# A four-layer network on one core: the transfers of the first attention in another order, a slot between producer and reader, and one layer's weight preparation moved behind the pooled sum

## The chip, the core and the metric

The kernel runs on one core of one Trainium2 chip. A core has five engines that work side by side, each through its own list of instructions: TensorE (PE, matrix products), VectorE (DVE), ScalarE (ACT, functions by table), GpSimd (POOL) and SyncE (SP, which here issues transfers only). They meet at semaphores. Data lies in SBUF (128 partitions) and in PSUM (8 banks, written by PE). The metric is the device time in microseconds of one execution, lower is better; the median of several runs is compared.

## The reference, cut to what matters

64 images of 224x224 become 64 tokens of 64 features each, and then pass four pairs of an attention and a mixture of experts, with a residual around each. The change lies in the first attention and in what is prepared for the third mixture (named L2 in the reference, 2 in the kernel):

```python
u = jnp.einsum('lbe,fe->lbf', emb, w1)
q = jnp.einsum('lbe,fe->lbf', emb, w2)
c = jnp.einsum('lbe,fe->lbf', jnp.cumsum(emb, axis=0), w3) + b3
gate = jax.nn.sigmoid(u[None, :, :, :] + (q + c)[:, None, :, :])
scores = jnp.einsum('tibe,e->tib', gate, w0)          # t and i: 64 images each
...
return jnp.einsum('tib,ibe->tbe', scores * causal, emb)
# the mixture behind it: its router reads the mean over an image's tokens,
# and its loads are a sum over all images
logits = jnp.mean(x, axis=1) @ Wr + br
expected_loads = routing_weights.sum(axis=0) * (N / B)
...
# third mixture: layer norm with a gain and a bias of each expert
xe = xn[None, :, :] * ln_g[:, None, :] + ln_b[:, None, :]
h = jax.nn.gelu(jnp.einsum('end,edh->enh', xe, W1) + b1[:, None, :], approximate=False)
```

Two things follow. The first mixture can start only when the attention of all 64 images is done, since its router needs the sum over all of them: the front (images, tokens, first attention) is a stage of its own, and what it takes is added whole to the rest. And `ln_b @ W1` is a constant, which the kernel adds to `b1` once, before it scales `W1` by `ln_g`.

## The kernel before, in words

**Front.** Eight image transfers of 1.6 MB each (SP, L984, tile `BIG`, three buffers) feed eight token steps `tok`: PE reduces the rows (L632), ACT or DVE copies (L659), PE transposes (L642), DVE copies (L675), PE reduces the columns (L650), DVE copies (L679). Two token steps make a quarter of 16 images. A quarter's `prep` makes tokens from it (PE L689, DVE L737), layer norm (DVE L313, L315, ACT L322, DVE L326, POOL L330 and L331, DVE L350), running sums (PE L698, copied by ACT L723 and DVE L759) and projections (PE L706, L711, copied by ACT L728 and DVE L772).

**Items.** The gates of the first attention are made in 44 pieces, the items: 4 of quarter 0, 8 of quarter 1, 16 each of quarters 2 and 3. Of an item DVE and POOL add `u + (q + c)` (both at L791), ACT applies the sigmoid in place (L817), PE sums with `w0` (L831). Four buffers take turns. When a quarter's items are over, its `attend` follows: DVE masks the scores (L906), PE turns them (L843), ACT copies (L886), PE multiplies with the keys in four rounds (L856), ACT and DVE copy a half each (L876), PE transposes (L864), DVE adds to `H` (L919), layer norm, PE transposes (L871), ACT copies (L896), DVE sums to image means (L928).

**Order.** `front_plan` deals out slots: each step of `tok`, `prep` and `attend` has a slot, each item has one, and every engine runs its part of a slot in the order of the slots. The slots themselves are not times; what an engine waits for are semaphores. Each engine works strictly in order, so an instruction that waits holds up everything behind it on its engine.

**Transfers.** SP's list is `front_sp`: seven images, `keep(0)`, the eighth image, `keep(1)`, 46 transfers of weights of the later layers (`late`, L1012), `keep(2)`, `keep(3)`, and two last weights that lie where the front keeps its own data (L1017). `keep(q)` stores a quarter's tokens to DRAM in 8 pieces (L991), waits until they have landed, loads them in another layout into `H` (L996, 2 pieces), waits for the quarter's layer norm and moves its result into the key layout (L1001, 8 pieces, tile `LNB`). DVE overwrites the token tile of the quarter before only when its store has landed (wait ahead of L737), and the normed tile only when the keys have been moved (wait ahead of L313). ACT issues six small transfers of its own at the start (`early`, L1741), and ACT and DVE wait for all six before they do anything else.

**Preparation for the third mixture.** The thread `setup` runs in the slots of `attend 3`: 16 products with one column each for `ln_b @ W1` (PE L468) between the third and the fourth key round, `wqT` by `wkT` for the second attention (PE L474, ACT L480), and on DVE the addition to `b1` (L486) and seven small scalings (L488, L492). POOL then scales `w1_2` by `ln_g` (L500, 8 instructions).

**Pooled sum.** `pooled_*`: PE multiplies the image means with the router (L384), DVE and ACT take softmaxes, PE sums over images (L387), DVE finds the two best experts in a chain of small instructions that ends in L430, PE spreads the weights (L389), and the steps of the first mixture begin: PE L1034, ACT L1082, DVE L1092, PE L1070, 32 steps in four groups.

## Time and profile before

| what | before |
|---|---|
| median of 3 runs | 935.87 us |
| the 3 runs | 929.22, 935.87, 944.07 us |
| the profiled execution | 940.16 us, of which the profile's span is 938.4 us |
| PE busy | 748.0 us (80%) |
| DVE busy | 560.2 us (60%) |
| ACT busy | 412.0 us (44%) |
| POOL busy | 193.4 us (21%) |
| mean granted clock of TensorE | 0.882 |

Times in the rows are microseconds from the start of the span unless marked ns. In the row of an instruction stand its start, its duration, engine, line, tile written and tile read, and in square brackets how long the engine had been idle before it and what ended that. The names of semaphores and lines are those of the kernel before. The front fills the first quarter of the span: the first mixture's first step is at 238 us.

### The profile page before, as it was taken

How to read it: one execution, taken by the hardware profiler on the slowest of the kernel's cores; microseconds unless marked ns; L12 is line 12 of the kernel's file. 1: busy time of each engine (PE TensorE's matmuls, PEld its weight loads, DVE VectorE, ACT ScalarE, POOL GpSimd, SP SyncE). 2: the span in 40 equal slices, each digit the busy share in tenths (PEclk: the TensorE clock that was granted, in tenths of full speed). 3: DMA queues.
4: the chain of work that ended last, by engine and by line, in shares of the span. 5: the costliest groups of instructions: out<-in, count | busy, mean ns of one | idle time of the engine just before them, and what ended most of it. 6: DMA issues, size and time to landing. Idle time of an engine off the chain costs nothing. (4 is left out here: it accounts for less than half of the span.)

```text
span 938.4 us, 13235 instructions
## 1 busy us (share of the span) xinstructions
PE 748.0 (80%) x5300; PEld 295.2 (31%) x5300; DVE 560.2 (60%) x886; ACT 412.0 (44%) x450; POOL 193.4 (21%) x205
## 2 busy tenths in 40 slices
PE   1649767774688858784898888999899999989993
PEld 0215442343122333333543322333333333322220
DVE  0238648643467786778367687455745756575563
ACT  0026537851344535341333445455464454444451
POOL 1014356735002232102202202000000000202022
PEclk9978957875699977696588999999999999998997
DMA  9664510010000000000000000000000000000000
GB/s 245 201 163 118 156 30 12 1 46 23 1 0 1 1 1 1 1 1 1 2 1 1 1 1 0 2 1 1 1 1 1 1 1 1 12 1 10 2 12 12
DMA packets 19369, 25.01 MB, mean 27 GB/s; under 512 B 14732, under 2 KB 15908, under 8 KB 18156
## 3 DMA queue, kind: packets, MB, share of 16 engines
q1 hardware_dynamic: 18444, 23.48, 9.2%
q8 instruction: 42, 0.69, 0.3%
q10 hardware_dynamic: 864, 0.69, 0.3%
q14 instruction: 19, 0.16, 0.1%
HBM read 21.01 MB, written 2.10 MB: 25 GB/s over the span
## 5 line engine op out<-in xcount | busy, mean ns | idle before, releaser
L1097 DVE TENSOR_TENSOR BIG<-BIG,PS 128x1024 f32<-128x1024 f32 x144 | 175.3, 1217 | 182.1 <-PE PS L1051 106.6
L1082 ACT ACTIVATE BIG<-PS,p_b 128x1024 f32<-128x1024 f32 x176 | 196.2, 1115 | 195.7 <-PE PS L1034 195.3
L1034 PE MATMUL PS<-XM,p_w 64*128 64x512 f32 x704 | 210.2, 670 | 12.3 <-ACT BIG L1082 12.3
L1070 PE MATMUL PS<-BIG,p_w 128*64 128x512 f32 x704 | 195.0, 633 | 8.6 <-DVE BIG L1115 5.4
L330 POOL TENSOR_SCALAR SMALL<-SMALL 128x8 f32<-128x8 f32 x20 | 4.6, 232 | 407.0 <-DVE SMALL L326 406.9
L1034 PEld LDWEIGHTS PS<-XM,p_w 64*128 64x128 f32 x704 | 58.0, 195 | 84.0 <-ACT BIG L1082 47.0
L1070 PEld LDWEIGHTS PS<-BIG,p_w 128*64 128x64 f32 x704 | 35.4, 137 | 136.5 <-issue 80.9
L1092 DVE TENSOR_TENSOR BIG<-BIG,PS 128x1024 f32<-128x1024 f32 x32 | 39.0, 1220 | 30.9 <-ACT BIG L1082 29.6
L1051 PE MATMUL PS<-BIG,p_sel 48*128 48x512 bf16 (+1 forms) x224 | 45.1, 399 | 8.2 <-DVE BIG L1097 8.0
L1051 PEld LDWEIGHTS PS<-BIG,p_sel 48*128 48x128 bf16 (+1 forms) x224 | 10.7, 92 | 103.6 <-issue 60.7
L791 POOL TENSOR_TENSOR BIG<-p_w,WORK 128x768 f32<-128x768 f32 (+2 forms) x22 | 35.6, 1631 | 32.0 <-DVE WORK L772 24.9
L817 ACT ACTIVATE BIG<-BIG 128x2048 f32<-128x2048 f32 (+1 forms) x22 | 37.9, 1749 | 8.3 <-DVE BIG L791 7.3
L817 ACT ACTIVATE XT<-XT 128x2048 f32<-128x2048 f32 (+1 forms) x22 | 38.2, 1751 | 3.9 <-DVE XT L791 2.5
L330 POOL TENSOR_SCALAR LNS<-LNS 128x8 f32<-128x8 f32 x16 | 3.5, 216 | 170.1 <-DVE LNS L326 169.8
L331 POOL TENSOR_TENSOR SMALL<-SMALL,HALFPOW 128x8 f32<-128x8 f32 x20 | 32.8, 1639 | 1.7
L831 PE MATMUL PS<-BIG,p_w 128*32 128x128 f32 (+3 forms) x256 | 28.0, 553 | 6.5 <-ACT BIG L817 6.5
L831 PE MATMUL PS<-XT,p_w 128*32 128x128 f32 (+3 forms) x256 | 25.4, 501 | 7.8 <-ACT XT L817 7.8
L791 DVE TENSOR_TENSOR XT<-p_w,PS 128x1024 f32<-128x1024 f32 (+4 forms) x22 | 29.7, 1357 | 1.9 <-PE PS L831 1.9
L791 POOL TENSOR_TENSOR XT<-p_w,WORK 128x768 f32<-128x768 f32 (+2 forms) x18 | 29.8, 1670 | 1.8 <-PE PS L831 1.8
L632 PE MATMUL PS<-BIG,p_rowmap 112*32 112x448 f32 x128 | 19.6, 745 | 12.3 <-DMA BIG<-in_x 12.3
L642 PE MATMUL PS<-p_I,BIG 128*112 128x128 f32 x32 | 6.5, 340 | 26.4 <-ACT BIG L659 13.9
L331 POOL TENSOR_TENSOR LNS<-LNS,HALFPOW 128x8 f32<-128x8 f32 x16 | 26.3, 1645 | 1.3
(282 smaller groups left out, 1037.6 us busy)
## 6 DMA issues: line engine op xcount, KB each, us to landing
BIG<-in_x SPq DMA_DIRECT2D x8, 1568.0 KB, 9.3
p_w<-in_w SPq DMA_DIRECT2D x2, 1024.0 KB, 5.0
p_w<-in_w SPq DMA_DIRECT2D x3, 512.0 KB, 3.5
h_scratch<-XA SPq DMA_DIRECT2D x32, 32.0 KB, 4.4
H<-h_scratch SPq DMA_DIRECT2D x8, 128.0 KB, 2.8
LNB<-XA SPq DMA_DIRECT2D x32, 32.0 KB, 2.0
out<-H SPq DMA_DIRECT2D x8, 128.0 KB, 2.5
p_w<-in_w SPq DMA_DIRECT2D x2, 256.0 KB
```

What stands on the lines that cost most here:

```text
L330: pool_chain.link(p, nc.gpsimd.tensor_scalar(stat(st, 3, g), stat(st, 2, g), 1.0 / D, EPS, ALU.mult, ALU.add))
L331: nc.gpsimd.tensor_tensor(stat(st, 3, g), stat(st, 3, g), HALFPOW[:, 0:8], ALU.pow).then_inc(S["rstd"], 1)
L632: ins = nc.tensor.matmul(PS[32 * g:32 * g + 32, b, 0:448], w["rowmap"][:, c, :], IMG[0:112, u % 3, 2 * g:2 * g + 2, c, :], start=c == 0, s ...
L791: return tensor_tensor(gate_view(x)[:, first:first + n], u, c, ALU.add)
L817: nc.scalar.activation(GATE[x % 4][:, 0:n], GATE[x % 4][:, 0:n], ACT.Sigmoid).then_inc(s_gate, 1)
L831: ins = nc.tensor.matmul(PS[32 * g:32 * g + 32, q % 2, 0:8 * ni].rearrange("p (t i) -> p t i", t=8), w["w0"][:, k, :], gate[:, p - first + ...
L1034: ins = nc.tensor.matmul(PS[:, ZB + b, :], w[f"w1_{n}"][r, c * P:(c + 1) * P], XM[r, g * 512:(g + 1) * 512], start=True, stop=True)
L1051: ins = nc.tensor.matmul(PS[:, BB + b, :], w[f"sel_{n}"][rows(n, b), e * P:(e + 1) * P], WT3[rows(n, b), g * 512:(g + 1) * 512], start=Tru ...
L1070: ins = nc.tensor.matmul(PS[64 * b:64 * b + 64, YB, :], w[f"w2_{n}"][:, c, :], HW[:, k % 2, b * 512:(b + 1) * 512], start=n == 0 and c == ...
L1082: nc.scalar.activation(HB[:, k % 2, :], z, GELU[n], bias=w[f"b1_{n}"][:, c:c + 1]).then_inc(s_hact, 1)
L1092: nc.vector.tensor_tensor(HW[:, k % 2, :].rearrange("p (i t) -> p i t", t=NT), HB[:, k % 2, :].rearrange("p (i t) -> p i t", t=NT), image_ ...
L1097: nc.vector.tensor_tensor(HW[:, k % 2, :], HB[:, k % 2, :], spread_w, ALU.mult).then_inc(s_scaled, 1)
```

## The change

Five edits, all in the front and around its end.

1. **SP's order.** `keep` is split into `store(q)` and `keys(q)`. The order is now six images, `store(0)`, image 6, `keys(0)`, image 7, `store` and `keys` of quarters 1, 2 and 3, then the 46 late weights, then the last two. Inside `keys` the keys are moved first, and the wait for the stores and the loads of `H` come behind.
2. **Start.** ACT and DVE no longer wait for all six early transfers; PE's own wait for them, ahead of its first use, stays.
3. **Slots.** `prep` takes 9 slot steps in place of 7 and `attend` 12 in place of 10: a step that reads what another engine made in the step before now stands a step later. The first item stands in slot 17 (it was 15), the plan has 77 slots (it was 74).
4. **The two halves of the attended rows** have a semaphore each, and DVE's half (L876) no longer waits for ACT's.
5. **`setup`** is no thread any more: PE's part follows L387, ACT's stands before the first mixture, DVE's behind the pooled sum, POOL's behind `pool_prepares`.

```diff
         def pooled_pe(pe):
+            pe.wait_ge(s_late, 16 * n_late)
             pe.wait_ge(s_mean, NQ)
...
             nc.tensor.matmul(PS[0:64, 0, 0:8], w["ones64"][:, 0:64], RT[0:64, 0, 0, :], start=True, stop=True).then_inc(s_load, 1)
+            setup_pe(pe)
             pe.wait_ge(s_imgw, 1)
...
         def setup_pe(pe):
-            yield 1
             pe.wait_ge(s_late, 16 * n_late)
-            b = ring.claim(pe, ("b1", 0, 0))
             for c in range(16):
-                ins = nc.tensor.matmul(PS[:, b, c:c + 1], w["w1_2"][0:64, c * P:(c + 1) * P], w["lnb"][0:64, c // 2:c // 2 + 1],
+                ins = nc.tensor.matmul(PS[:, 3, c:c + 1], w["w1_2"][0:64, c * P:(c + 1) * P], w["lnb"][0:64, c // 2:c // 2 + 1],
                                        start=True, stop=True)
...
-                        "prep": [(0, "f", 1, 1), (4, "xic", 2, 5), (5, "u", 1, 6), (5, "q", 1, 99)],
-                        "attend": [(0, "st", 1, 1), (1, "at", 2, 5), (5, "h", 1, 6), (9, "xm", 1, 10)],
...
+                        "prep": [(0, "f", 1, 1), (4, "xic", 2, 6), (6, "u", 1, 8), (6, "q", 1, 99)],
+                        "attend": [(0, "st", 1, 1), (1, "at", 2, 6), (6, "h", 1, 7), (10, "xm", 1, 12)]}
+        FRONT_LENGTH = {"tok": 3, "prep": 9, "attend": 12}
...
         def attend_dve(v, q):
-            yield 5
-            ring.wait_filled(v, ("at", 0, q))
+            yield 6
+            v.wait_ge(s_att[1], q + 1)
             if q >= 1:
                 ring.wait_filled(v, ("h", 0, q - 1))
-            v.wait_ge(s_at0, q + 1)
-            att_copy(v, nc.vector.tensor_copy, q, 1).then_inc(ring.drain(("at", 0, q)), 1)
+            att_copy(v, nc.vector.tensor_copy, q, 1).then_inc(s_at1, 1)
...
-            for u in range(7):
+            for u in range(6):
                 image(u)
-            keep(0)
+            store(0)
+            image(6)
+            keys(0)
             image(7)
-            keep(1)
+            for q in range(1, NQ):
+                store(q)
+                keys(q)
             for name in late:
                 sp.dma_start(w[name][:], a[name]).then_inc(s_late, 16)
-            keep(2)
-            keep(3)
...
         @block_.scalar
-            s.wait_ge(s_early, 16 * n_early)
             front_act(s)
             pooled_act(s)
             s.wait_ge(s_late, 16 * n_late)
+            setup_act(s)
             blocks_act(s)
...
         @block_.vector
-            v.wait_ge(s_early, 16 * n_early)
             front_dve(v)
             pooled_dve(v)
+            setup_dve(v)
             blocks_dve(v)
```

**SP, from the first image on.** `in_x` are images, `h_scratch` the stored tokens, `LNB` the keys, `p_II` the first of the late weights. Before:

```order
L984 DMA BIG<-in_x 112x3584 x3
L984 DMA BIG<-in_x 112x3584 [waits rows_reduced] x4
L991 DMA h_scratch<-XA 16x512 [waits tokens_in_h0]
L991 DMA h_scratch<-XA 16x512 x7
L996 DMA H<-h_scratch 64x8x64 [waits h0_stored]
L996 DMA H<-h_scratch 64x8x64
L1001 DMA LNB<-XA 16x512 [waits ln0_out]
L1001 DMA LNB<-XA 16x512 x7
L984 DMA BIG<-in_x 112x3584 [waits rows_reduced]
```

After:

```order
L978 DMA BIG<-in_x 112x3584 x3
L978 DMA BIG<-in_x 112x3584 [waits rows_reduced] x3
L985 DMA h_scratch<-XA 16x512 [waits tokens_in_h0]
L985 DMA h_scratch<-XA 16x512 x7
L978 DMA BIG<-in_x 112x3584 [waits rows_reduced]
L993 DMA LNB<-XA 16x512 [waits ln0_out]
L993 DMA LNB<-XA 16x512 x7
L998 DMA H<-h_scratch 64x8x64 [waits h0_stored]
L998 DMA H<-h_scratch 64x8x64
L978 DMA BIG<-in_x 112x3584 [waits rows_reduced]
```

The store of quarter 0 now stands ahead of image 6, its keys directly behind image 6, and no wait for the store stands ahead of the keys.

**DVE, around the layer norm of quarter 1 and the first gate addition** (the addition is the instruction that writes `BIG` from `p_w1_3`). Before:

```order
L766 COPY CARRY<-WORK 64x64 [waits sums_in_xc]
L772 COPY WORK<-PS 128x512 [waits projected]
L737 TENSOR_TENSOR XA<-PS,p_tokb 128x512 [waits h0_stored,tokens_done]
L313 TENSOR_REDUCE LNS<-XA 128x8 [waits token_rows_turned,keys_moved,tokens_in_h0]
L315 SCALAR_TENSOR_TENSOR XA<-LNS,XA 128x512 [waits ln0_sum]
L791 TENSOR_TENSOR BIG<-p_w1_3,PS 128x1280 [waits projected,keys_copied]
L326 TENSOR_REDUCE LNS<-LNB 128x8 [waits ln0_squared]
```

After:

```order
L729 TENSOR_TENSOR XA<-PS,p_tokb 128x512 [waits h0_stored,tokens_done]
L314 TENSOR_REDUCE LNS<-XA 128x8 [waits token_rows_turned,keys_moved,tokens_in_h0]
L316 SCALAR_TENSOR_TENSOR XA<-LNS,XA 128x512 [waits ln0_sum]
L758 COPY CARRY<-WORK 64x64 [waits sums_in_xc]
L764 COPY WORK<-PS 128x512 [waits projected]
L327 TENSOR_REDUCE LNS<-LNB 128x8 [waits ln0_squared]
L651 COPY BIG<-PS 128x448 [waits rows_transposed,rows_reduced]
L667 COPY XM<-PS 112x512 [waits maps_done,rows_transposed]
L783 TENSOR_TENSOR BIG<-p_w1_3,PS 128x1280 [waits projected,keys_copied]
```

Between the instruction that waits for the keys and the first gate addition stood one other instruction, now there stand six.

**PE, from the last key rounds to the first step of the first mixture.** Before:

```order
L856 MATMUL PS<-LNB 64x16 x47
L468 MATMUL PS<-p_lnb,p_w1_2 128x1 [waits bank4_drained,late_params_loaded]
L468 MATMUL PS<-p_lnb,p_w1_2 128x1 x15
L856 MATMUL PS<-LNB 64x16 x16
L474 MATMUL PS<-p_wkT,p_wqT 64x64 [waits bank6_drained]
L474 MATMUL PS<-p_wkT,p_wqT 64x64
L864 MATMUL PS<-p_I,p_w2_3 128x64 [waits bank2_drained,bank3_drained]
```

After:

```order
L389 MATMUL PS<-BIG,p_ones64 64x8 [waits pooled_probs]
L470 MATMUL PS<-p_lnb,p_w1_2 128x1 [waits late_params_loaded]
L470 MATMUL PS<-p_lnb,p_w1_2 128x1 x15
L474 MATMUL PS<-p_wkT,p_wqT 64x64 x2
L392 MATMUL PS<-BIG,p_ones64 128x512 [waits image_weights]
L1032 MATMUL PS<-XM,p_w1_0 128x512 [waits bank2_drained]
```

The 18 products stood inside the last attention step; they now stand between the sum over images and the product that waits for DVE's chain.

**ACT, at the first mixture.** Before:

```order
L397 ACTIVATE RV<-RV 64x1 [waits pooled_gap]
L1082 ACT_TABLE_LOAD [waits expert_up]
L1082 ACTIVATE BIG<-PS,p_b1_0 128x1024 [waits late_params_loaded]
L1082 ACTIVATE BIG<-PS,p_b1_0 128x1024 [waits expert_up]
L1082 ACTIVATE BIG<-PS,p_b1_0 128x1024 [waits expert_scaled,expert_up] x11
```

After:

```order
L400 ACTIVATE RV<-RV 64x1 [waits pooled_gap]
L479 ACTIVATE AW<-PS 128x64 [waits query_key_product,late_params_loaded]
L1080 ACT_TABLE_LOAD
L1080 ACTIVATE BIG<-PS,p_b1_0 128x1024 [waits expert_up] x2
L1080 ACTIVATE BIG<-PS,p_b1_0 128x1024 [waits expert_scaled,expert_up] x11
```

The load of the function table stood behind the wait for the first product and now stands ahead of it.

## Rows read from the trace of the kernel before

**Rows 1.** ACT in order of time: start, duration, instruction, idle before it

```profile
15.61 1.28 ACT L659 ACT_TABLE_LOAD   x1 [15.61 <-PE PS L632]
27.48 0.53 ACT L659 COPY BIG<-PS 128x448 f32<-128x448 f32 x1 [10.58 <-DMA p_w<-in_w]
...
69.13 3.89 ACT L817 ACTIVATE BIG<-BIG 128x2048 f32<-128x2048 f32 x2
...
106.86 1.90 ACT L817 ACTIVATE XT<-XT 128x2048 f32<-128x2048 f32 x1
...
123.76 1.49 ACT L817 ACTIVATE BIG<-BIG 128x1536 f32<-128x1536 f32 x1 [0.83 <-DVE BIG L791]
...
140.89 0.58 ACT L876 COPY p_w<-PS 64x512 f32<-64x512 f32 x1 [6.35 <-PE PS L856]
...
164.23 3.70 ACT L817 ACTIVATE BIG<-BIG 128x2048 f32<-128x2048 f32 x2
```

**Rows 2.** DVE in order of time, same columns

```profile
65.75 0.69 DVE L313 TENSOR_REDUCE LNS<-XA 128x8 f32<-128x512 f32 x1 [7.18 <-DMA LNB<-XA]
...
67.08 1.48 DVE L791 TENSOR_TENSOR BIG<-p_w,PS 128x1280 f32<-128x1280 f32 x1
...
120.86 0.69 DVE L313 TENSOR_REDUCE LNS<-XA 128x8 f32<-128x512 f32 x1 [7.08 <-DMA LNB<-XA]
```

**Rows 3.** SP's issues in order of time: start, time they took, line, count

```profile
59.22 5.05 SPq L1001 DMA_DIRECT2D LNB<-XA  x8
...
81.35 0.58 SPq L1012 DMA_DIRECT2D p_II<-in_II  x1
...
106.73 5.02 SPq L991 DMA_DIRECT2D h_scratch<-XA  x8
```

**Rows 4.** Line 984's issues at 2.6 to 3.1, then at 15.6: issue and landing

```profile
L984 SPq DMA_DIRECT2D BIG<-in_x x2: 428/428/428, 2.6 to 3.1; - x2
DMA to landing us min/median/max: 15.7/18.7/21.8
...
L984 SPq DMA_DIRECT2D BIG<-in_x x1: 312/312/312, 15.6 to 15.6; - x1
DMA to landing us min/median/max: 14.7/14.7/14.7
```

**Rows 5.** Line 991's landings: issued at 48.4 to 51.8, then at 119.5 to 122.9

```profile
DMA to landing us min/median/max: 5.9/6.6/7.6
...
DMA to landing us min/median/max: 1.7/1.7/1.8
```

**Rows 6.** PE in order of time, in the items of quarter 2

```profile
130.92 1.51 PE L831 MATMUL PS<-BIG,p_w 128*32 128x384 f32 x8
132.36 1.89 PE L856 MATMUL PS<-LNB 32*64 32x16 f32 x32
...
151.52 0.85 PE L831 MATMUL PS<-XT,p_w 128*32 128x384 f32 x8
```

**Rows 7.** Windows: PE, PEld, DVE, ACT, POOL busy, granted clock, DMA share, GB/s

```profile
128.00:132.00 4.00, 4.00 (x48) 2.70 (x44) 2.18 (x3) 3.10 (x4) 4.00 (x4) 0.50 0.00 0
...
208.00:212.00 4.00, 4.00 (x33) 3.96 (x32) 0.00 (x0) 0.00 (x0) 0.00 (x0) 0.50 0.00 0
```

**Rows 8.** PE in order of time, from the last key rounds on

```profile
208.85 6.98 PE L468 MATMUL PS<-p_lnb,p_w 64*128 64x1 f32 x32
...
238.19 1.22 PE L389 MATMUL PS<-BIG,p_ones 64*128 64x512 f32 x1 [6.01 <-DVE BIG L430]
...
244.52 2.08 PE L1034 MATMUL PS<-XM,p_w 64*128 64x512 f32 x4 [2.56 <-ACT BIG L1082]
...
257.03 1.13 PE L1034 MATMUL PS<-XM,p_w 64*128 64x512 f32 x4 [0.21 <-ACT BIG L1082]
```

**Rows 9.** DVE's half of the attended rows, and ACT's first table of the mixture

```profile
218.48 0.68 DVE L876 COPY p_w<-PS 64x512 f32<-64x512 f32 x1 [2.37 <-ACT p_w L876]
...
242.06 1.28 ACT L1082 ACT_TABLE_LOAD   x1 [6.00 <-remote]
```

More of the change, by code:

```diff
@@ L551, in front_plan @@
             free = {b: -1 for b in FRONT_RING}
[L552 removed]
+            waiting = [("tok", u) for u in range(UN)] + [("prep", q) for q in range(NQ)] + [("attend", q) for q in range(NQ)]
             going, t, x = [], 0, 0
@@ L1753, in _ @@
             pool_prepares(p)
+            setup_pool(p)
             blocks_pool(p)
```

107 lines of the change are left out of this document (51 added, 56 removed), and 1 row of the table FRONT_CLAIMS.

## The prediction

> **What bounds the kernel now.** I read the chain of waits on the page first; it says nothing of the front, so I took the front engine by engine in order of time, and asked at each long gap of ACT and DVE what ended it. The items need ACT: a sigmoid of 2048 columns takes 1.9 us, one of 1536 takes 1.5 [rows 1]. 44 of them are about 75 us, yet the front ends at 238 us. The gaps are these.
>
> 1. ACT copies the first image rows at 27.48, though it could at 15.6. It first loads its table, then waits for the last early transfer, the one for `w0` [rows 1].
> 2. DVE stands 7.18 us until 65.75, until the keys of quarter 0 have been moved [rows 2]; that order waits on SP behind the store and the load of the tokens, and begins only at 59.22 [rows 3].
> 3. The last sigmoid of quarter 1 starts at 106.86, the first of quarter 2 at 123.76 [rows 1]. Between them quarter 3's store leaves SP only at 106.73, because the late weights occupy it from 81.35 [rows 3]; DVE waits for the keys until 120.86 [rows 2].
> 4. Quarter 2's sigmoids last from 123.76 to 164.23, 40.5 us [rows 1] for 16 x 1.5 = 24 us of work. In it ACT waits 6.35 us for the key rounds [rows 1]. TensorE is at 1.2 GHz there (granted 0.50) and busy without a pause [rows 7]: an item and a key round take 1.51 + 1.89 = 3.4 us [rows 6].
> 5. After the last item everything is serial. PE's 16 products L468 take 6.98 us between the key rounds [rows 8].
>
> **The change, part by part.**
>
> *Start.* ACT's copy may begin at 15.6, 11.9 us earlier [rows 1]. PE's own wait for the early transfers stands behind the rows of image 2. Image 2 lands at 3.1 + 21.8 = 24.9 [rows 4], its rows follow, and `w0` is there at 27.5: no new wait. Cover for this is image 1, which lands at 2.6 + 15.7 = 18.3 [rows 4], just when it would be wanted. So the tokens of quarter 0 come about 11.8 us sooner.
>
> *Keys of quarter 0: what is late next.* SP can now issue them at about 37, but in its queue transfers follow each other: stores issued behind an image took 5.9 to 7.6 us to land, without one 1.7 [rows 5]. Image 3 lands at 15.6 + 14.7 = 30.3, images 2 and 3 are 5.4 us apart [rows 4]. With 5.4 to 5.8 us for each of images 4, 5 and 6, and 1.3 to 2 us for the stores and again for the keys, the keys are there at 49 to 52. I take 50 instead of 65.75: -15.7 us. SP's other waits are covered by this queue.
>
> *First item.* DVE now does six instructions, not one, between that reduction and the first gate addition. Before, the addition came 1.3 us behind it (67.08 against 65.75 [rows 2]). At some 0.7 us for each 512 columns and one turn to PE for the transposes I estimate 5.5 us. This is the price of the later slot, and it goes by this row alone: -15.7 + 4.2 = about -11.5 at the first sigmoid, 57.6 instead of 69.13 [rows 1].
>
> *Quarters 0 and 1.* The same work with steps in another order. DVE has more copies ahead of a gate addition in quarter 0, and it now does the layer norm of quarter 3 before quarter 1's last item; I allow 3.5 us. Bounds: 0 (the readers no longer arrive early) and 7 (one slip of the length seen at the keys [rows 2]). The last sigmoid of quarter 1 then starts at about 98.9, -8.
>
> *Between quarters 1 and 2.* The gap of 123.76 - 106.86 = 16.9 us [rows 1] shrinks to a sigmoid and a wait of one or two us, 3.5 us: -13.4. SP has nothing else to do now; the keys of quarter 2 are issued about 5 us after its layer norm and land in 2 us, ahead of DVE. The late weights, 46 issues in 106.73 - 81.35 = 25.4 us [rows 3], now follow quarter 3 at about 109 and are all issued by 135; the first reader is the router behind 190. Without that cover of 55 us a wait would be paid one for one. Sum here: -8 - 13.4 = about -21.5.
>
> *Quarter 2.* TensorE fell to 1.2 GHz in the idle time before quarter 2. That idle time goes. At the higher level an item takes 0.85 instead of 1.51 [rows 6]; a key round at the same ratio 1.06 instead of 1.89. Five pairs cost 17 us and would cost 9.6, and ACT, at 1.5 each, is again the slower one. I take -6. Bounds: 0, if TensorE is at 1.2 GHz anyway, and -10, if the later slot also hides the handovers. Quarter 3 I leave as it is.
>
> *Tail.* L468 leaves the chain: -7.0 [rows 8]; the two products L474, which ran beside the last key products, give perhaps 0.2. DVE's half copy no longer follows ACT's: -0.7 [rows 9]. DVE's seven small scalings also leave; unpriced, under 1 us. Behind the sum over images PE sat idle for 6.01 us before L389 [rows 8]. Into that go L468 with 6.98 and L474 at the same 6.98 / 16 = 0.44 for each product, 0.9: +1.9. ACT's table load of 1.28 us stood behind the first product, at 242.06 [rows 9], and now runs ahead of it: -1.3. POOL's 8 scalings go into time in which it idles. Sum: -7.0 - 0.2 - 0.7 + 1.9 - 1.3 = -7.3, with the scalings about -8.
>
> *A rule against a row.* In 208 to 212 TensorE was busy for 4.00 of 4.00 us, with narrow products, and the granted clock stayed at 0.50 [rows 7]. So I expect L468 in its new place to leave the clock alone, and the first steps of the mixture to run at 1.2 GHz as before. The Trainium skill, TensorE: Matmul & The Clock Gate, section What's actually happening, says that sustained activity releases the throttle, whatever is issued. By the rule the setup products would bring TensorE to 2.4 GHz for the mixture's first steps; by the row they bring nothing.
>
> *Sum.* -21.5 - 6 - 8 = -35.5. The profiled execution took 940.16 us, so 904.7; it lies 4.3 us above the median of 935.87, and counted from the median the sum gives 900.4. I say **902**. Behind the front nothing is changed but the place in time.
>
> **The rivals.**
>
> *Quarter 2 gains nothing* (chance 0.17). TensorE stays low, or the longer `attend` costs what the clock gives. For it: it was at 0.50 while busy [rows 7]. Against: the idle time that came before is gone. -35.5 + 6 = -29.5, and with the full 7 us in quarters 0 and 1, -26: 906 to 911.
>
> *Images come more slowly* (0.07). Each image behind the stores may take 7.6 us and not 5.6, since the stores landed up to 7.6 late [rows 5]: +6 us at the keys, 908.
>
> *The mixture starts at 2.4 GHz* (0.10). This is the place of the rule above. The first product group takes 2.08 us low and 1.13 high [rows 8]. With four of them, and one saving of the same size for the down products, 5 x 0.95 = 4.7 us more: 897.
>
> *The transfers were not what bound it* (0.05). DVE and ACT reach quarter 2 no more than 10 us sooner, since the longer slots hold back quarters 0 and 1 as well. Against: at 65.75 and 120.86 the profile names the transfers as what ended the wait [rows 2]. -10 - 8 = -18: 918 to 922.
>
> *Slower* (0.02). TensorE stays at 1.2 GHz in the first mixture. A step of the mixture needs two product groups, about 0.95 us each dearer when low [rows 8], 1.9 a step. From 35.5 / 1.9 = 19 steps on the gain is spent, and with all 32 steps the time is 904.7 + 61 = 965. For it: a product group is still low at 244.52. Against: at 257.03 it is high [rows 8]; it rose once products of 512 columns followed each other, and these are unchanged.
>
> **How the numbers follow.** Forecast 0.59, with its own range 892 to 912; the rivals 0.17, 0.07, 0.10, 0.05 and 0.02. The median is of few runs, which lay 15 us apart before. The range 888 to 916 takes in the first three rivals. Faster by over 2% (about what a measurement of this kernel can tell from no change) means below 917: 0.59 + 0.17 + 0.07 + 0.10 = 0.93, less 0.02 for the tails, and a little of the fourth rival; I say 0.92. Within 2%: 0.06. Slower: 0.02.
>
> **What would show it right or wrong.** Start: ACT's first copy at 15.6, the second image's rows at 18 to 19. Keys: DVE's reduction of quarter 1 at 49 to 52, still with a wait for the keys. First sigmoid at 57 to 58. First sigmoid of quarter 2 at 101 to 104, with no wait for a transfer ahead of it. Granted clock near 1.0 in quarter 2, and the quarter over in 34 to 35 us. Last item to the first step of the mixture 8 us shorter; L468 in a stretch with the clock at 0.50; the table load ahead of the first product. The forecast is wrong if the layer norms of quarters 1 and 3 still wait for transfers for long, if the quarters 0 and 1 grow by more than 7 us, or if TensorE's clock in the first mixture is not what it was.

## The result, and the profile after

The change made the kernel faster: 910.88 us median of 4 runs (905.2 to 914.5) against 933.88 us median of 4 runs of before, a ratio of 0.972 [0.9675, 0.9765]. In a second series on another chip (experiment 1) the same kernel had 905.21 against 937.54 us, 0.9696 [0.9644, 0.9748]. The forecast was 902 us with a range of 888 to 916; the sign and the range held. The forecast gain was 35.5 us; the medians of the two series give 23.0 and 32.3, the ratios 26 and 28.5. The ratios leave out every execution more than 1.5% above the fastest of its kernel (three of six in experiments 3 and 9, two in 6 and 11, one in 10 and one of seven in 12), and the profiles of experiments 3 and 12 are of such executions, so that their times are not compared.

| what | before | after |
|---|---|---|
| profiled execution | 940.16 us | 909.49 us |
| span of the profile | 938.4 us | 907.8 us |
| first sigmoid of quarter 0 | 69.13 | 59.74 |
| last sigmoid of quarter 1 starts | 106.86 | 107.55 |
| first sigmoid of quarter 2 | 123.76 | 109.60 |
| first step of the mixture (ACT) | 243.4 | 210.30 |
| from there to the end | 695.0 | 697.5 |
| granted clock, mean | 0.882 | 0.891 |

So the front gave 33.1 us and the rest took 2.5 back; together the 30.6 us between the spans. Lines below are those of the kernel after (L809 is the sigmoid, L783 the gate addition, L823 the product with `w0`, L848 the key rounds, L314 the reduction of a layer norm, L470 the bias products, L1032 and L1080 the mixture's first product and its activation).

ACT in order of time, the answer to [rows 1]:

```profile
15.63 0.53 ACT L651 COPY BIG<-PS 128x448 f32<-128x448 f32 x1 [10.70 <-PE PS L624]
...
59.74 1.91 ACT L809 ACTIVATE BIG<-BIG 128x2048 f32<-128x2048 f32 x1
61.93 1.91 ACT L809 ACTIVATE BIG<-BIG 128x2048 f32<-128x2048 f32 x1 [0.28 <-DVE BIG L783]
64.15 1.00 ACT L715 COPY WORK<-PS 64x1024 f32<-64x1024 f32 x1 [0.31 <-PE PS L690]
68.51 1.91 ACT L809 ACTIVATE XT<-XT 128x2048 f32<-128x2048 f32 x1 [3.36 <-DVE XT L783]
72.01 1.91 ACT L809 ACTIVATE XT<-XT 128x2048 f32<-128x2048 f32 x1 [1.59 <-DVE XT L783]
...
91.27 1.91 ACT L809 ACTIVATE XT<-XT 128x2048 f32<-128x2048 f32 x1 [4.70 <-DVE XT L783]
...
107.55 1.91 ACT L809 ACTIVATE XT<-XT 128x2048 f32<-128x2048 f32 x1 [0.50 <-DVE XT L783]
109.60 1.48 ACT L809 ACTIVATE BIG<-BIG 128x1536 f32<-128x1536 f32 x1
...
143.75 3.70 ACT L809 ACTIVATE BIG<-BIG 128x2048 f32<-128x2048 f32 x2
```

The start is where it was forecast, quarter 2 follows quarter 1 at once and lasts 34.15 us (143.75 - 109.60) in place of 40.47. But between the first sigmoid and the last of quarter 1 lie 47.8 us, where before it was 37.7: ACT waits for DVE's additions again and again.

DVE in order of time, the answer to [rows 2]; the second piece is what stands ahead of quarter 1's last addition:

```profile
51.81 0.69 DVE L314 TENSOR_REDUCE LNS<-XA 128x8 f32<-128x512 f32 x1 [2.87 <-DMA LNB<-XA]
...
102.20 0.69 DVE L729 TENSOR_TENSOR XA<-PS,p_tokb 128x512 f32<-128x512 f32 x1
102.92 0.69 DVE L314 TENSOR_REDUCE LNS<-XA 128x8 f32<-128x512 f32 x1
103.64 0.69 DVE L316 SCALAR_TENSOR_TENSOR XA<-LNS,XA 128x512 f32<-128x512 f32 x1
104.25 0.68 DVE L913 TENSOR_TENSOR H<-H,PS 128x512 f32<-128x512 f32 x1
104.97 0.69 DVE L314 TENSOR_REDUCE LNS<-H 128x8 f32<-128x512 f32 x1
105.69 0.69 DVE L316 SCALAR_TENSOR_TENSOR XA<-LNS,H 128x512 f32<-128x512 f32 x1
106.30 1.21 DVE L783 TENSOR_TENSOR XT<-p_w,PS 128x1024 f32<-128x1024 f32 x1
```

The wait for quarter 0's keys ends at 51.81 in place of 65.75; the wait of 7.08 us ahead of quarter 3's layer norm is gone (102.92, no bracket). PE in order of time behind the last items, the answer to [rows 8], and ACT's table for the mixture, the answer to [rows 9]:

```profile
181.62 4.38 PE L848 MATMUL PS<-LNB 64*64 64x16 f32 x128 [0.69 <-ACT LNB L881]
...
199.15 6.98 PE L470 MATMUL PS<-p_lnb,p_w 64*128 64x1 f32 x32
...
211.46 2.08 PE L1032 MATMUL PS<-XM,p_w 64*128 64x512 f32 x4 [1.22 <-ACT BIG L1080]
```

```profile
206.88 1.28 ACT L1080 ACT_TABLE_LOAD   x1
```

Windows (columns as in [rows 7]; the granted clock is the number behind POOL's count, 1.00 for 2.4 GHz and 0.50 for 1.2 GHz): the first third of quarter 2, and the bias products in their new place.

```profile
112.00:124.00 12.00, 11.58 (x188) 6.80 (x182) 9.65 (x11) 9.45 (x9) 9.58 (x7) 0.95 0.33 68
...
200.00:204.00 4.00, 4.00 (x20) 4.00 (x20) 3.10 (x21) 0.41 (x2) 0.00 (x0) 0.50 0.03 6
```

### The profile page after: what moved, and what is told of

Its sections match the earlier page's. It is cut to its first block, busy times and chain, and to the rows that moved or that the text cites. A ratio compares the mean times of both kernels' runs of the same rounds, so it can differ in the third digit from the quotient of the medians.

```text
span 907.8 us, 13232 instructions
## 1 busy us (share of the span) xinstructions
PE 747.8 (82%) x5300; PEld 292.5 (32%) x5300; DVE 562.8 (62%) x886; ACT 411.5 (45%) x450; POOL 194.8 (21%) x205
## 4 chain that ended last, share of the span: by engine, by line
PE 34%; DVE 10%; issue 3%; ACT 2%; POOL 1%; POOLq 0%; DVEq 0%; ACTq 0%
PE PS L1068 11%; PE PS L1032 11%; DVE BIG L1095 3%; PE PS L1049 3%; PE PS L1559 2%; PE PS L1588 2%; PE PS L1548 1%; PE PS L1537 1%; ACT BIG L1080 1%; PE PS L1064 1%; PE PS L1178 1%; DVE BIG L1116 1%; PE PS L1595 1%; PE PS L1102 1%; DVE BIG L1487 0%
## 5 line engine op out<-in xcount | busy, mean ns | idle before, releaser
L1080 ACT ACTIVATE BIG<-PS,p_b 128x1024 f32<-128x1024 f32 x176 | 196.2, 1115 | 198.5 <-PE PS L1032 196.0
L1032 PE MATMUL PS<-XM,p_w 64*128 64x512 f32 x704 | 210.7, 671 | 10.7 <-ACT BIG L1080 10.7
L1032 PEld LDWEIGHTS PS<-XM,p_w 64*128 64x128 f32 x704 | 58.2, 196 | 82.8 <-ACT BIG L1080 45.8
L1068 PEld LDWEIGHTS PS<-BIG,p_w 128*64 128x64 f32 x704 | 35.6, 138 | 136.9 <-issue 84.8
L809 ACT ACTIVATE XT<-XT 128x2048 f32<-128x2048 f32 (+1 forms) x22 | 38.2, 1751 | 12.1 <-DVE XT L783 10.2
L783 POOL TENSOR_TENSOR BIG<-p_w,WORK 128x768 f32<-128x768 f32 (+2 forms) x22 | 36.9, 1692 | 24.1 <-ACT p_w L720 11.4
L809 ACT ACTIVATE BIG<-BIG 128x2048 f32<-128x2048 f32 (+1 forms) x22 | 38.2, 1752 | 7.4 <-DVE BIG L783 4.3
L823 PE MATMUL PS<-BIG,p_w 128*32 128x128 f32 (+3 forms) x256 | 24.8, 492 | 11.1 <-ACT BIG L809 11.0
L823 PE MATMUL PS<-XT,p_w 128*32 128x128 f32 (+3 forms) x256 | 24.7, 491 | 9.8 <-ACT XT L809 9.6
L624 PE MATMUL PS<-BIG,p_rowmap 112*32 112x448 f32 x128 | 21.0, 794 | 12.8 <-DMA BIG<-in_x 12.8
L783 DVE TENSOR_TENSOR XT<-p_w,PS 128x1024 f32<-128x1024 f32 (+4 forms) x22 | 29.4, 1357 | 2.5 <-PE PS L823 2.4
L783 POOL TENSOR_TENSOR XT<-p_w,WORK 128x768 f32<-128x768 f32 (+2 forms) x18 | 29.9, 1667 | 4.0 <-PE PS L823 4.0
L783 DVE TENSOR_TENSOR BIG<-p_w,PS 128x1024 f32<-128x1024 f32 (+3 forms) x22 | 25.7, 1186 | 0.3 <-PE PS L823 0.2
```

Of the source, the lines that this page charges most:

```text
L624: ins = nc.tensor.matmul(PS[32 * g:32 * g + 32, b, 0:448], w["rowmap"][:, c, :], IMG[0:112, u % 3, 2 * g:2 * g + 2, c, :], start=c == 0, s ...
L783: return tensor_tensor(gate_view(x)[:, first:first + n], u, c, ALU.add)
L809: nc.scalar.activation(GATE[x % 4][:, 0:n], GATE[x % 4][:, 0:n], ACT.Sigmoid).then_inc(s_gate, 1)
L823: ins = nc.tensor.matmul(PS[32 * g:32 * g + 32, q % 2, 0:8 * ni].rearrange("p (t i) -> p t i", t=8), w["w0"][:, k, :], gate[:, p - first + ...
L1032: ins = nc.tensor.matmul(PS[:, ZB + b, :], w[f"w1_{n}"][r, c * P:(c + 1) * P], XM[r, g * 512:(g + 1) * 512], start=True, stop=True)
L1068: ins = nc.tensor.matmul(PS[64 * b:64 * b + 64, YB, :], w[f"w2_{n}"][:, c, :], HW[:, k % 2, b * 512:(b + 1) * 512], start=n == 0 and c == ...
```

## The experiments

Twelve kernels ran, in four groups; each is compared with the kernel before on its own chip. The table gives that ratio, and the profile's time of the first mixture step. A difference of 0.01 in the ratio is 9.4 us, since the kernel before took 936 us in the first group. A difference of two ratios is known to 6 to 9 us either way, if their two intervals are taken as independent: where an effect below is smaller than that, the ratios do not show it, and only single profiles speak for it.

| | kernel | ratio, 95% interval | first step |
|---|---|---|---|
| 1 | changed kernel | 0.9696 [0.9644, 0.9748] | 207.7 |
| 2 | 1 with the old slots | 0.9652 [0.9607, 0.9698] | 203.3 |
| 3 | 1 with SP's old order | 0.9813 [0.9737, 0.9889] | 230.7 |
| 4 | 1 with `setup` in attend 3 | 0.9822 [0.9755, 0.9888] | 221.0 |
| 5 | 1, old slots in `prep` alone | 0.9663 [0.9596, 0.9729] | 200.0 |
| 6 | 1, old slots in `attend` alone | 0.9750 [0.9678, 0.9821] | 216.9 |
| 7 | 3 with the late weights last | 0.9777 [0.9727, 0.9827] | 216.3 |
| 8 | 1 with the early waits back | 0.9800 [0.9749, 0.9851] | 218.2 |
| 9 | 1, attends two slots later | 0.9623 [0.9569, 0.9678] | 206.2 |
| 10 | 5 with wide products in the tail | 0.9701 [0.9655, 0.9747] | 203.5 |
| 11 | 5 with the bias products in quarter 3 | 0.9656 [0.9611, 0.9700] | 209.7 |
| 12 | 5 with gate additions ahead | 0.9613 [0.9572, 0.9654] | 221.2 |

### 1 to 4: one part undone at a time

The first is the changed kernel itself, without an edit.

> The changed kernel once more, as the base for the three beside it, and with a second trace. If the shortfall of the median (23 us gained, 35.5 forecast) is noise of single executions, the ratio to the kernel before moves by up to 1% from the 0.972 measured, and the front (from the start to ACT's first step of the first mixture, 210.3 us in the first trace) moves with it by up to 5 us. If the shortfall is a fixed cost of the change, the ratio is 0.972 within 0.3%, and the last sigmoid of quarter 1 starts at 107 to 108 again.

It ran as in the first series: the ratio moved by 0.0024, first step at 207.7 in place of 210.3, the rest 697.6. The last sigmoid of quarter 1 starts at 105.0, since the keys came 2.7 us sooner; from the first sigmoid to it are 47.9 us again. So the shortfall is for the most part a fixed cost.

```diff
-        FRONT_LENGTH = {"tok": 3, "prep": 9, "attend": 12}
+        FRONT_LENGTH = {"tok": 3, "prep": 7, "attend": 10}
```

(with the steps of both threads numbered as before)

> The changed kernel with the slot plan of before (prep 7, attend 10 steps, the first item in slot 15); all other edits stay. Theory A: the slots cost what was missing in quarters 0 and 1, since on DVE copies that wait for PE now stand ahead of gate additions. Then the last sigmoid of quarter 1 starts 5 to 9 us sooner (about 100), and the whole is 4 to 8 us faster than the changed kernel, unless quarter 2 loses what the slots gave there. Theory B: the missing time is TensorE at 1.2 GHz in 82 to 89 us, which has nothing to do with slots. Then quarters 0 and 1 take as long as in the changed kernel, within 2 us, wherever the clock falls in the same way. Theory C: the later slots pay in quarter 2 (34 us against 40): without them quarter 2 takes 38 to 40 us.

The slots seem to cost time: 0.0044 in the ratio, 4.1 us, which the ratios can't tell from nothing. The profiles say where. From the reduction of quarter 1 to the end of quarter 1's last sigmoid the changed kernel takes 57.8 us (49.11 to 106.9), this one 42.7 (52.07 to 94.8). Behind it the changed kernel starts quarter 2 at once, this one after 4.9 us, and its quarter 2 takes 35.4 us where the other takes 34.3. So 15 us are lost, most of them come back, and the net is 4 to 8. The last sigmoid of quarter 1 starts 12.1 us sooner, more than the 5 to 9 of theory A. Quarter 2 is short without the slots too: its gain is not theirs, and theory C falls. Theory B has a share, as experiment 4 shows.

```diff
-            store(0)
-            image(6)
-            keys(0)
-            image(7)
-            for q in range(1, NQ):
-                store(q)
-                keys(q)
+            keep(0)
+            image(7)
+            keep(1)
             for name in late:
...
+            keep(2)
+            keep(3)
```

> The changed kernel with the order of transfers of before (seven images, then store, load and keys of a quarter together, the late weights ahead of quarters 2 and 3). Forecast by the working of the prediction: DVE's reduction of quarter 1 waits for the keys until about 60 instead of 52, the reduction of quarter 3 until 115 or more, so 18 to 24 us slower than the changed kernel and a gain of only 3 to 8 us over the kernel before. Rival (the transfers did not bind): within 5 us of the changed kernel.

The order is worth 0.0117, 11.0 us, give or take 9. That is less than the 18 to 24 forecast; the medians of all six executions are 20.2 us apart (its own ran from 913.7 to 931.8 us), so its size stays uncertain.

```diff
-            setup_pe(pe)
...
+        FRONT_LENGTH = {"tok": 3, "prep": 9, "attend": 12, "setup": 5}
```

> The changed kernel with the preparation of the third mixture back inside the last attention step, as before (PE, ACT, DVE and POOL parts). By the prediction: 7 us more between the key rounds and 1 us more at DVE, 0.6 us less ahead of the image weights (1.9 of wait less, 1.3 of table load more): 7 to 8 us slower than the changed kernel. The tail measured 10.4 us shorter and not 8; if the rest comes from TensorE staying at 2.4 GHz in the key rounds, the 128 products of the key rounds take 6 us here and not 4.4, and it is 9 to 11 us slower.

The move is worth 0.0126, 11.8 us, where 9 to 11 were said for the case that the key rounds slow down as well. From quarter 3's end to the mixture's first step it takes 43.2 us here, 32.4 in the changed kernel. PE in order of time in this kernel (L859 is the key round, L471 the bias products):

```profile
181.57 4.54 PE L859 MATMUL PS<-LNB 64*64 64x16 f32 x96 [0.69 <-ACT LNB L892]
186.04 6.98 PE L471 MATMUL PS<-p_lnb,p_w 64*128 64x1 f32 x32
192.95 1.78 PE L859 MATMUL PS<-LNB 64*64 64x16 f32 x29
```

13.2 us stand where the changed kernel has 4.38: the bias products take not only their own 6.98 us with them. Without them the fourth key round runs through at the speed of the first, and all 128 products take less than the 96 here.

This kernel shows one thing more, which is not about the tail. Its slots in quarters 0 and 1 are those of the changed kernel, and yet its quarter 1 takes 25.8 us from the first sigmoid to the end of the last, where the changed kernel takes 28.9; TensorE was granted 0.98 in it, there 0.83. PE in order of time, behind the same pauses of 0.95 and 0.44 us, in the changed kernel (L823 products with `w0`, L848 a key round, L624 the reduction of the rows):

```profile
82.52 1.93 PE L823 MATMUL PS<-BIG,p_w 128*32 128x256 f32 x16
84.38 1.89 PE L848 MATMUL PS<-LNB 16*64 16x16 f32 x32
86.20 3.21 PE L624 MATMUL PS<-BIG,p_rowmap 112*32 112x448 f32 x16
```

and in experiment 4 (L834, L859 and L635 are the same three):

```profile
84.80 1.07 PE L834 MATMUL PS<-BIG,p_w 128*32 128x256 f32 x16
85.80 1.11 PE L859 MATMUL PS<-LNB 16*64 16x16 f32 x32
86.83 1.71 PE L635 MATMUL PS<-BIG,p_rowmap 112*32 112x448 f32 x16
```

The three are 3.1 us longer at 1.2 GHz, which is the whole difference of the two quarters. So of what the changed kernel loses in quarter 1, 3.1 us are TensorE's clock; why it fell in one kernel and not in the other is open.

### 5 and 6: which half of the slots

```diff
-        FRONT_LENGTH = {"tok": 3, "prep": 9, "attend": 12}
+        FRONT_LENGTH = {"tok": 3, "prep": 7, "attend": 12}
```

> The changed kernel with the slot between producer and reader taken out of the preparation of a quarter alone (length 7 in place of 9, the first item of a quarter two slots earlier); the attention's own slots stay as in the changed kernel. From the runs so far, the slot edit as a whole costs 15.1 us from the reduction of quarter 1 to the last item of quarter 1 (57.8 against 42.7 us) and gives 7.4 us back later. Theory A: the cost comes from the preparation, whose later slots delay the first items and put the instructions of preparation q+1 behind the items of q; then this kernel is like the one with all old slots, 902 us, and quarter 1 ends about 43 to 46 us after its reduction. Theory B: the cost comes from the attention's longer length, which pushes two quarters' work onto the same slots; then it stays at 905 us, with 55 us or more from that reduction to the end of quarter 1.

```diff
-        FRONT_LENGTH = {"tok": 3, "prep": 9, "attend": 12}
+        FRONT_LENGTH = {"tok": 3, "prep": 9, "attend": 10}
```

> The changed kernel with the slot taken out of the attention alone (length 10 in place of 12); the preparation keeps its slots (length 9). Theory A (the preparation's slots cost quarters 0 and 1): quarter 1 ends about 55 to 58 us after its reduction as in the changed kernel, the time 904 to 907 us. Theory B (the attention's slots cost it): about 43 to 48 us, and 900 to 903 us. In both the start stays as in the changed kernel, with ScalarE's first copy at 15.7 us.

Theory A holds in the profiles. With the old `prep` quarter 1 ends 43.0 us after its reduction, with the old `attend` 55.0. The slots in `prep` cost; those in `attend` seem to give 3 to 4 us: from the reduction of quarter 1 to the mixture's first step it is 158.6 us with them against 161.5 with the new `prep`, and 147.3 against 151.3 with the old one. The ratios show neither (0.9696 against 0.9750; 0.9663 against 0.9652), and with a median of 914.8 us experiment 6 missed the 904 to 907 us of theory A; 6.3 us of its later first step are keys that came later. ACT in experiment 5, to be laid beside ACT after:

```profile
56.11 3.89 ACT L809 ACTIVATE BIG<-BIG 128x2048 f32<-128x2048 f32 x2
60.08 1.91 ACT L809 ACTIVATE XT<-XT 128x2048 f32<-128x2048 f32 x1
63.75 1.01 ACT L715 COPY WORK<-PS 64x1024 f32<-64x1024 f32 x1 [1.76 <-PE PS L690]
```

Its reduction was at 52.72, so the first sigmoid comes 3.4 us behind it, after the change 7.9 (51.81, 59.74). Three items of quarter 0 are done ahead of the copy L715, after the change two are, and the third waits 3.36 us for DVE, the fourth 1.59. Quarter 0 takes 10.5 us against 14.2. In quarter 1 it is 23.3 against 28.9 (25.8 in experiment 4, where the clock stayed high), and TensorE has 2.4 GHz throughout, where the changed kernel shows 0.86:

```profile
72.00:96.00 24.00, 22.38 (x400) 13.11 (x390) 20.26 (x25) 18.17 (x13) 12.01 (x10) 1.00 0.15 35
```

```profile
80.00:107.00 27.00, 23.24 (x350) 12.88 (x348) 21.16 (x25) 16.48 (x13) 12.53 (x9) 0.86 0.13 29
```

(the first window is of experiment 5, the second of after.) Experiment 5 then waits 5.3 us between quarters 1 and 2, and it starts the mixture at 200.0.

### 7 and 8: the transfers and the start by themselves

```diff
-            store(0)
-            image(6)
-            keys(0)
-            image(7)
-            for q in range(1, NQ):
-                store(q)
-                keys(q)
+            keep(0)
+            image(7)
+            keep(1)
+            keep(2)
+            keep(3)
             for name in late:
```

> The changed kernel with SyncE's transfers in the old order (all eight images ahead of the store and the keys of quarter 0, and those of each quarter together), but the late weights still last, behind them, where the kernel with the whole old order has them ahead. The whole old order cost 20.2 us in the medians (925.4 against 905.2) and 22.4 in the spans. Theory A: the late weights in the middle of the queue are what cost quarters 1 to 3 (the reductions of quarters 1 and 3 came 5.2 and 13.1 us later at the same clock), then this kernel takes 907 to 911 us. Theory B: keys that wait behind images cost it, then it takes 918 to 926 us.

Its median is 913.4 us, and neither theory's figure holds; the 20.2 us in the text came from medians, by the ratios the whole order is 11.0 us. Of these 0.0081, 7.6 us, come from the early stores and keys, and 0.0036, 3.4 us, from the late weights; the second can't be told from nothing. DVE in order of time: the wait at quarter 0's keys is back, and ahead of quarter 3's layer norm there is none.

```profile
57.90 0.69 DVE L314 TENSOR_REDUCE LNS<-XA 128x8 f32<-128x512 f32 x1 [7.18 <-DMA LNB<-XA]
...
109.47 0.69 DVE L314 TENSOR_REDUCE LNS<-XA 128x8 f32<-128x512 f32 x1
```

In experiment 3 the reduction of quarter 3 waited 7.55 us, like in the kernel before.

```diff
         def _(s):
+            s.wait_ge(s_early, 16 * n_early)
...
         def _(v):
+            v.wait_ge(s_early, 16 * n_early)
```

> The changed kernel with the wait for all the early weights put back ahead of ScalarE's and VectorE's first work, and nothing else changed. The forecast put the start at 11.8 us. Theory A: the first copy comes at 26 to 28 us as before the change and everything behind it slides, so that the time is 10 to 12 us above the changed kernel's, 915 to 917 us. Theory B: the front is bound by the transfers in quarters 0 and 1 anyway, and most of it comes back; then it takes 905 to 909 us.

Theory A: 0.0104, 9.7 us, and a median of 915.0 us; only the first copy comes later than its 26 to 28 us. ACT in order of time:

```profile
30.26 0.53 ACT L651 COPY BIG<-PS 128x448 f32<-128x448 f32 x1 [12.20 <-DMA p_w<-in_w]
...
67.58 1.91 ACT L809 ACTIVATE BIG<-BIG 128x2048 f32<-128x2048 f32 x1
```

The first sigmoid comes at 67.58, 10.5 us later than in experiment 1 (57.0), and each later quarter 11 us.

The four parts add up: 9.7 + 11.0 + 11.8 - 4.1 = 28.4 us, and the change as a whole is (1 - 0.9696) x 936 = 28.5. Each part is known to 6 to 9 us only, so that this close an agreement is luck. The fourth edit, the semaphores of the two halves, was not undone by itself; in the profiles DVE's half copy starts 0.04 us behind ACT's (186.06 and 186.02), where before it was 0.71.

### 9: what quarter 1 meets

```diff
-        ATTEND_FROM = (22, 30, 46, 0)
+        ATTEND_FROM = (24, 32, 48, 0)
```

> The changed kernel with the earliest slots of attends 0 to 2 moved from 22, 30 and 46 to 24, 32 and 48, as far as the items of a quarter moved when the preparation grew from 7 to 9. It tells apart why the longer preparation costs quarters 0 and 1: from the reduction of quarter 1 to the last item of quarter 1 it is 57.8 us with it and 43.0 without (one run of each), 4.5 of them before the first item, 3.8 inside quarter 0 and 5.7 inside quarter 1. Theory A: the 5.7 us inside quarter 1 come from attend 0, which now meets those items two items earlier; then this kernel has quarter 1 (end of quarter 0's last to end of quarter 1's last) in 30 to 33 us in place of 35.6, and takes 900 to 903 us. Theory B: what the items of quarters 0 and 1 meet is the work of preparations 1 to 3 (transposes, scans, row and column products), which stands in the same place; then quarter 1 stays at 35 to 36 us and the time at 904 to 907 us.

Theory A has its figure in the profile: quarter 1 takes 32.1 us in place of 35.6, and from the reduction of quarter 1 to the mixture's first step it is 156.7 us against 158.6. But its cause isn't shown by this. Experiment 4, with the attends unmoved, has quarter 1 in 32.4 us. TensorE was granted 0.93 in quarter 1 here, where experiment 1 has 0.83, and 1.5 us of slow products are left of the 3.1; that accounts for 1.6 of the 3.5 us, by my estimate from the durations of PE's products, and leaves at most 1.9 for the attention. The ratio is the better by 0.0073, which can't be told from nothing.

### 10 and 11: the tail

Experiment 10 adds products that nobody reads, and leaves out nothing:

```diff
             if q == NQ - 1:
+                pe.wait_ge(s_late, 16 * n_late)
+                for k in range(6):
+                    nc.tensor.matmul(PS[:, 3, :], w["ones64"][:, :], w["w1_2"][0:64, 0:512], start=True, stop=True)
```

> The kernel with the old slots in the preparation alone, and in addition eight products of 512 columns that nobody reads, where TensorE stands idle ahead of the mixture: six behind the last attention's transposes (6.36 us idle there), one behind the transposes of the means (1.49 us), one behind the logits (1.67 us). Nothing of the result changes. Theory A: they keep TensorE at 2.4 GHz, so that the 16 bias products take about half of 6.98 us, the spread of the weights no longer waits for them (1.3 us), and the first mixture starts at 2.4 GHz, where its first products cost about half as much; then the tail is 2 to 4 us shorter than 32.7 us and the time 896 to 899 us. Theory B: the clock falls in the waits of the chain of small operations all the same, and the products only delay what stands behind them; then the tail is 32.7 us or up to 2 us longer and the time 900 to 904 us.

Six of the eight are shown. Theory B, and dearer than it said: the tail is 37.4 us, 4.7 longer than in experiment 5. PE in order of time (L863 are the added products, two passes each), and windows:

```profile
176.27 10.55 PE L863 MATMUL PS<-p_w,p_ones 64*128 64x512 f32 x12
...
192.31 6.98 PE L471 MATMUL PS<-p_lnb,p_w 64*128 64x1 f32 x32
```

```profile
176.00:186.00 10.00, 10.00 (x17) 4.04 (x15) 3.45 (x5) 0.63 (x1) 5.14 (x14) 0.50 0.17 52
186.00:192.00 6.00, 6.00 (x13) 1.89 (x12) 1.75 (x7) 2.08 (x3) 0.78 (x3) 0.50 0.00 0
192.00:199.00 7.00, 7.00 (x35) 6.97 (x34) 4.81 (x27) 0.41 (x2) 0.00 (x0) 0.50 0.01 4
...
210.00:220.00 10.00, 9.38 (x30) 2.20 (x32) 3.96 (x4) 4.45 (x4) 0.00 (x0) 0.82 0.00 0
```

TensorE is busy for all of the 23 us of the first three windows, and the grant stays at 0.50; it rises between 210 and 220. It had fallen before the added products began: 1.00 from 168 to 172, 0.58 from 172 to 176. So theory A, that they keep the clock up, was not put to the test as it was meant; what is shown is that they did not bring it back. A product of 512 columns takes 0.88 us a pass, so the six, with 10.55 us, fill more than the idle time of 6.36 us they were meant for, and hold up L869, the transposes of the means, which start at 186.75.

```diff
-            setup_pe(pe)
...
+                        "setup": [(1, "b1", 1, 2), (2, "aw", 1, 3)]}
+                return x >= FIRST_ITEM[3] + 9
```

> The kernel with the old slots in the preparation alone, and the 16 bias products, the product of queries and keys, its scaling on ScalarE and the addition to the bias on VectorE in quarter 3, where ScalarE sets the pace; GpSimd's scaling of the weights and the mix scalings stay behind the pooled sum. Theory A: quarter 3 hides them and the tail loses what they cost there: the spread of the weights starts with the end of VectorE's chain and not 1.3 us later, and with ScalarE's part gone from the tail up to 0.5 us more; so the tail is 1 to 2 us shorter than 32.7 us, quarter 3 stays at 33.8 us, and the time is 898 to 900 us. Theory B: quarter 3 grows by what its TensorE takes (up to 3.5 us for the narrow products), and the time is 901 to 904 us.

Theory A falls, and quarter 3 grows by twice what theory B said: it takes 41.1 us in place of 33.8, and the tail is 33.6, no shorter. PE and ACT in quarter 3 (L834 is the product with `w0`, L820 the sigmoid, L902 the copy of the turned rows):

```profile
156.44 1.94 PE L834 MATMUL PS<-BIG,p_w 128*32 128x512 f32 x8 [2.46 <-ACT BIG L820]
158.31 6.98 PE L471 MATMUL PS<-p_lnb,p_w 64*128 64x1 f32 x32
```

```profile
168.24 0.58 ACT L902 COPY XM<-PS 128x512 f32<-128x512 f32 x1 [7.32 <-PE PS L875]
```

The narrow products hold PE for 6.98 us, at a granted clock of 0.50 (it was 0.66 from 154 to 158, ahead of them), and ACT, in order, waits 7.32 us for a product behind them: the engine that sets the pace is stopped by its neighbour. The ratio is that of experiment 5 all the same. In this profile 8 us come back behind the mixture's first step, of which below; whether they do in its other runs can't be seen.

### 12: the order on VectorE

```diff
-                for thread in running:
+                ahead = 0 if ITEMS[ITEM_AT.get(t + 1, 0)][1] else NQ
+                for thread in running[:ahead]:
                     thread.run(t)
                 if t + 1 in ITEM_AT:
                     gate_dve(v, ITEM_AT[t + 1])
+                for thread in running[ahead:]:
+                    thread.run(t)
```

> The kernel with the old slots in the preparation alone (900.6 us, ratio 0.966), and VectorE's gate addition of an item put ahead of the other work of its slot (for the first item of a quarter only ahead of the attention's work). It tests whether the items of quarters 0 and 1 are late because the addition stands behind the instructions of preparations and attentions in VectorE's order. In that kernel 5.3 us pass between quarter 1's last activation and quarter 2's first, while VectorE works through the reductions and copies of preparation 3 and attention 0 ahead of the addition. Theory A: the order on VectorE is what costs; the gap shrinks by the 2.0 us of attention 0's three instructions, each item of quarter 1 comes up to 1 us sooner (23.3 us from first to last before, 19 to 22 now), and the time is 895 to 899 us. Theory B: the additions wait for ScalarE or TensorE to free what they write to, or the work put behind them (row and column products, projections) is needed as soon, so that what the items gain the later quarters lose; then quarters 0 and 1 keep their lengths within 1 us and the time is 899 to 904 us.

Inconclusive. The ratio is the lowest of all, 0.9613, but its interval overlaps that of experiment 5. Its profile bears out no gain: quarter 1 lasts 25.1 us from first to last, and the step to quarter 2 still takes 5.8. Experiments 2, 5, 9 and 12 are all below the changed kernel by 0.003 to 0.008; their intervals overlap its own and each other's.

## Why the prediction was right, and where it was off

**Start.** Right: the first copy at 15.63, the second image's rows at 18.63, and 9.7 us in the total against the 11.8 forecast.

**Keys of quarter 0.** Right: forecast at 50, at 51.81 and 49.11 in the two profiles, still with a wait. But two profiles hide the spread. In the other kernels with this order of the first transfers it was 49.5 to 55.4, and over 53 in experiments 4, 6 and 11. Experiment 4 issued the keys at 36.50, the changed kernel at 36.77, and they were there at 55.15 and 51.81: the transfers themselves took 3.6 us longer, and why is open. So the times of the first step in the table hold up to 6 us that no edit made.

**First item.** The price of 4.2 us was 4.5: 7.9 us behind the reduction with the slots, 3.4 without (experiment 5).

**Quarters 0 and 1.** This is the step that failed, in its size. I allowed 3.5 us for "the same work with steps in another order", 7 at most; from the first sigmoid to the start of quarter 1's last it became 10.1 us longer (47.8 against 37.7). That is one of the signs of a wrong forecast that the prediction named. The upper bound was made from one slip at the keys, as if there were one, and it left TensorE's clock out. The clock is 3.1 of the 10.1 us: three groups of products at 1.2 GHz in quarter 1, which experiment 4 ran at 2.4 GHz with the same slots. Without them the growth is 7.0, twice what I allowed. Experiments 2, 5 and 6 put it on the `prep` half of the slots, of which experiment 9 leaves at most 1.9 us to the attention that quarter 1 now meets earlier. How the rest comes about is argued, not shown: `prep` of the next quarter now stands beside more of the items, PE's transposes and row products run ahead of the copies that DVE waits for, and behind these, in order, wait the additions; the one test of the order on DVE, experiment 12, was inconclusive.

**Between quarters 1 and 2.** Right: 2.05 us between the two starts, forecast 3.5, and no transfer is waited for. But of this gap the change of order earned less than I booked for it: the late weights alone are 3.4 us (experiments 3 and 7), too little to be told from nothing. Where the items of quarter 1 last longer the wait lies beside them: in experiment 3's profile DVE waits 7.55 us for the keys, and still quarter 2 follows quarter 1 after 0.14 us. A gap in the chain was priced as if all of it were due to the wait at its end.

**Quarter 2.** Right in size and reason: 34.15 us, forecast 34.5. The granted clock was 0.95 in its first third and 0.90 over the whole, against 0.67 before; most items cost PE 0.85 us and a key round 1.11. That quarter 2 is also short with the old slots (35.4 us at 0.92, experiment 2) says that it is the clock, not the hand-over.

**Quarter 3 and tail.** Forecast 0 and -8, measured -2.2 and -10.4. The tail's term missed that the key rounds themselves run faster: 4.38 us for 128, where experiment 4 has 4.54 + 1.78 beside the 6.98. L470 in the new place, its 6.98 us, the clock of 0.50 beside it, the mixture's first product at 2.08 us, and the table load ahead of that product came as forecast. The weights' spread (L392) waited 1.3 us for them, from the end of DVE's chain at 205.18 to 206.47, where I had put 1.9. So [rows 7] bore out, against the Trainium skill's page TensorE: Matmul & The Clock Gate, section What's actually happening, by which sustained activity would have released the throttle: TensorE was busy 4.00 of 4.00 us and stayed at 0.50.

**Behind the front.** Forecast: nothing. Measured: +2.5 us, 2.4 of them in the first 31 steps of the first mixture, where steps 16 to 31 (counted from 0) take 2.9 us more and those before 0.5 less. A clock in the first mixture that is not what it was is the second sign of a wrong forecast that the prediction named; it came, and it cost little. PE in order of time in experiment 1 at two hand-overs between groups,

```profile
255.90 1.08 PE L1068 MATMUL PS<-BIG,p_w 128*64 128x512 f32 x4 [2.10 <-DVE BIG L1113]
...
257.54 2.08 PE L1032 MATMUL PS<-XM,p_w 64*128 64x512 f32 x4
...
281.22 1.93 PE L1068 MATMUL PS<-BIG,p_w 128*64 128x512 f32 x4 [2.54 <-DVE BIG L1113]
```

and in experiment 4 at the same two:

```profile
269.46 1.08 PE L1079 MATMUL PS<-BIG,p_w 128*64 128x512 f32 x4 [2.11 <-DVE BIG L1124]
...
271.06 1.13 PE L1043 MATMUL PS<-XM,p_w 64*128 64x512 f32 x4
...
293.46 1.08 PE L1079 MATMUL PS<-BIG,p_w 128*64 128x512 f32 x4 [2.54 <-DVE BIG L1124]
```

The pauses are equal, only in the one TensorE falls to 1.2 GHz. After the change and in experiments 1, 2, 3, 5 and 12 the steps up to the 31st take 89.6 to 90.0 us, before the change and in experiments 4 and 6 to 11 it is 87.5 to 88.0. As 7 and 8 have `setup` where 1 has it, its place is not the cause. What decides it is open.

By terms, against the forecast for the first step of 207.9: first sigmoid +2.1, quarters 0 and 1 +6.6, gap -1.4, quarter 2 -0.3, quarter 3 and tail -4.6, which gives 210.3; with the 2.5 behind it the gain is 30.6 in place of 35.5. That the total came so near is in part luck: the 6.6 us that quarters 0 and 1 cost too much were met by 4.6 us that the tail and quarter 3 gave unforeseen.

## What to carry to other kernels

A step that is put later to let its producer finish must be priced with what it now stands beside: count the instructions ahead of the pace-setting ones on every in-order engine, over all the slots that moved, and not one slip. Where TensorE's clock fell in one profile and not in another, lay them side by side product by product before an edit is blamed: here that was 3.1 us. Where one wait ends a gap, look at what would end it next before the whole gap is booked as gain. Work of many narrow products belongs where no engine waits for TensorE: behind the router's products it cost 1.3 us of waiting, in quarter 3 it stopped the engine that set the pace for 7 us.
